# x kept in six buffers from load to residual, in a fused adaLN attention and expert kernel

## What was changed

x has one tile with six buffers, loaded once per batch and read by the first norm and by the residual. The load of batch n waits for the residual of batch n - 6. SyncE's slot is reordered: x, then the second gate, then the first gate of batch k + 2 (it was k + 3). The payload has five buffers in place of four. W1 is loaded into the place of its low part and split there, in place. The last two slots of SyncE come ahead of the loads of the first expert rows. On VectorE the first routing step (`choose(before2, 0)`) comes after the fourth row maximum instead of before it. The rest is renaming: slots are plain numbers.

```diff
-PAYLOADS = 4
+PAYLOADS = 5
+X_TILES = 6
...
-        w1_raw = sb("w1_raw", [P, E * F])
...
-        x_raw = sb("x_raw", [P, 2, J, H])
-        x_res = sb("x_res", [P, 2, J, H])
+        x_tile = sb("x_tile", [P, X_TILES, J, H])
...
             def load_x(b):
-                wait_apart(sp, xn_ready, b.n - 1)
-                sp.dma_start(x_raw[:, b.p:b.p + 1, :, :]...).then_inc(x_loaded[b.p], 16)
-            def load_x_again(b):
-                wait_apart(sp, x1_ready, J * (b.n - 1))
-                sp.dma_start(x_res[:, b.p:b.p + 1, :, :]...).then_inc(x_res_loaded[b.p], 16)
+                wait(sp, x1_ready, J * (b.n - X_TILES + 1))
+                sp.dma_start(x_tile[:, b.x:b.x + 1, :, :]...).then_inc(x_loaded[b.x], 16)
...
-            load_gate1(batch_at(0, 0))
-            def slot(i, k):
-                load_x(batch_at(i, k + 4))
-                load_gate1(batch_at(i, k + 3))
-                load_gate2(batch_at(i, k))
-                load_x_again(batch_at(i, k + 1))
-                    sp.dma_start(w1_raw[:]..., W1...).then_inc(w1_loaded, 16)
+            def slot(k):
+                load_x(batch_at(k + 4))
+                load_gate2(batch_at(k))
+                load_gate1(batch_at(k + 2))
+                    sp.dma_start(w1_parts[:, :, 1, :].bitcast(F32), W1...).then_inc(w1_loaded, 16)
...
+            for k in range(B - 2, B):
+                slot(k)
             for n in range(PAYLOADS):
                 sp.wait_ge(scattered[n], ...)
             sp.wait_ge(early_ready, 1)
             for t in range(RING):
                 load_early(t)
-            for k in range(B - 2, B):
-                slot(0, k)
...
             def residual(b, j):
-                    dve.wait_ge(x_res_loaded[b.p], 16 * (b.h + 1))
-                                               x_res[:, b.p, j, :], ALU.mult, ALU.add)
+                                               x_tile[:, b.x, j, :], ALU.mult, ALU.add)
...
                 split_q(after)
-                choose(before2, 0)
...
                 find_max(now, 3)
+                choose(before2, 0)
                 invert_den(now, 0)
...
             def split_w1_lo(e):
-                nc.gpsimd.tensor_sub(w1_parts[:, e, 1, :], w1_raw[:, at], w1_parts[:, e, 0, :].bitcast(F32))
+                nc.gpsimd.tensor_sub(w1_parts[:, e, 1, :], w1_parts[:, e, 1, :].bitcast(F32),
+                                     w1_parts[:, e, 0, :].bitcast(F32))
```

More of the change, by code:

```diff
@@ L15, with batch_at @@
 EPS = 1e-5
-PAYLOADS = 4
[L19 to L24, removed]
+PAYLOADS = 5
+X_TILES = 6
+Batch = namedtuple("Batch", "n p h q r x xr")
+def batch_at(n):
+    return Batch(n, n % 2, n // 2, n % PAYLOADS, n // PAYLOADS, n % X_TILES, n // X_TILES)
 def adaln_block(nc, x_in, Wq, bq, Wr, br, W1, W2, c_in, wmod, out):
@@ L208, in adaln_block @@
         s_pad0 = sem("s_pad0")
-        x_loaded = [sem(f"x_loaded{n}") for n in range(2)]
-        x_res_loaded = [sem(f"x_res_loaded{n}") for n in range(2)]
+        x_loaded = [sem(f"x_loaded{n}") for n in range(X_TILES)]
         gate1_loaded = [sem(f"gate1_loaded{n}") for n in range(2)]
@@ L296, in real, with attention_slots @@
         def real(b):
-            return not isinstance(b.n, int) or 0 <= b.n < B
-        def attention_slots(eng, slot):
+            return 0 <= b.n < B
+        def attention_slots(slot):
             for k in range(-2, B):
-                slot(0, k)
+                slot(k)
         FFN_FROM, FFN_TO = EARLY // RING, (TILES - 2) // RING
@@ L325, in row @@
             def row(b):
-                return slice(b.n, b.n + 1) if isinstance(b.n, int) else bass.ds(b.n, 1)
+                return slice(b.n, b.n + 1)
             def load_x(b):
@@ L330, in load_x @@
                     return
-                wait_apart(sp, xn_ready, b.n - 1)
-                sp.dma_start(x_raw[:, b.p:b.p + 1, :, :].rearrange("p b j h -> p b (j h)"),
+                wait(sp, x1_ready, J * (b.n - X_TILES + 1))
+                sp.dma_start(x_tile[:, b.x:b.x + 1, :, :].rearrange("p b j h -> p b (j h)"),
                              x_view[row(b)].rearrange("b p f -> p b f")
-                             ).then_inc(x_loaded[b.p], 16)
-            def load_x_again(b):
-                if not real(b):
-                    return
-                wait_apart(sp, x1_ready, J * (b.n - 1))
-                sp.dma_start(x_res[:, b.p:b.p + 1, :, :].rearrange("p b j h -> p b (j h)"),
-                             x_view[row(b)].rearrange("b p f -> p b f")
-                             ).then_inc(x_res_loaded[b.p], 16)
+                             ).then_inc(x_loaded[b.x], 16)
             def load_gate1(b):
@@ L346, in load_gate1 @@
                     return
-                wait_apart(sp, v_ready, b.n - 1)
+                wait(sp, v_ready, b.n - 1)
                 sp.dma_start(gate1[:, b.p:b.p + 1, :], gates_dram[row(b), 0:H].unsqueeze(0).to_broadcast([P, 1, H])
@@ L361, in _ @@
             for n in range(2):
-                load_x(batch_at(0, n))
+                load_x(batch_at(n))
             sp.wait_ge(s_mod, 1)
@@ L366, in _ @@
             sp.wait_ge(s_mod_dram, 16)
-            load_gate1(batch_at(0, 0))
-            def slot(i, k):
-                load_x(batch_at(i, k + 4))
-                load_gate1(batch_at(i, k + 3))
-                load_gate2(batch_at(i, k))
-                load_x_again(batch_at(i, k + 1))
-                if isinstance(i, int) and k == -1:
-                    sp.dma_start(w1_raw[:].rearrange("h (e f) -> h e f", f=F), W1.rearrange("e h f -> h e f")
+            def slot(k):
+                load_x(batch_at(k + 4))
+                load_gate2(batch_at(k))
+                load_gate1(batch_at(k + 2))
+                if k == -1:
+                    sp.dma_start(w1_parts[:, :, 1, :].bitcast(F32), W1.rearrange("e h f -> h e f")
                                  ).then_inc(w1_loaded, 16)
-                if isinstance(i, int) and k == B - 6:
+                if k == B - 6:
                     sp.dma_start(w2_sb[:].rearrange("p (e k h) -> p e k h", e=E, k=KF),
@@ L456, in flip_xn @@
                 pe.wait_ge(xn_ready, b.n + 1)
-                if isinstance(b.n, int) and b.n == 0:
+                if b.n == 0:
                     pe.wait_ge(s_dve0, 6)
@@ L525, in flip_xn2 @@
                 pe.wait_ge(xn2_ready, b.n + 1)
-                if not isinstance(b.n, int) or b.n > 0:
+                if b.n > 0:
                     pe.wait_ge(place_link, 3 * (b.n - 1) + 1)
@@ L560, in places @@
                 pe.wait_ge(h2_ready, b.n + 1)
-                if isinstance(b.n, int) and b.n == EARLY_AFTER:
+                if b.n == EARLY_AFTER:
                     nc.tensor.matmul(side[0][:, J * E:J * E + E], ones[:], seen[:], start=True, stop=True)
@@ L622, in down, with slot @@
                 last.then_inc(down_done, 1)
-            def slot(i, k):
-                before2, before, now, after, after2 = (batch_at(i, k + d) for d in range(-2, 3))
-                ending = isinstance(i, int) and k == B - 1
+            def slot(k):
+                before2, before, now, after, after2 = (batch_at(k + d) for d in range(-2, 3))
+                ending = k == B - 1
                 score(now, 1)
@@ L651, in slot @@
                 flip_xn2(before)
-            attention_slots(pe, slot)
+            attention_slots(slot)
             def ffn_slot(i, k):
@@ L658, in ffn_slot @@
                 down(i, k)
-            last_but_one, last_one = batch_at(0, B - 2), batch_at(0, B - 1)
+            last_but_one, last_one = batch_at(B - 2), batch_at(B - 1)
             mix(last_one, 3)
@@ L698, in normalize1 @@
                 act.wait_ge(offset1_ready, b.n + 1)
-                act.wait_ge(x_loaded[b.p], 16 * (b.h + 1))
+                act.wait_ge(x_loaded[b.x], 16 * (b.xr + 1))
                 wait(act, xn_flipped, b.n)
                 for j in range(J):
-                    last = nc.scalar.activation(xn[:, j, :], x_raw[:, b.p, j, :], ACT.Identity,
+                    last = nc.scalar.activation(xn[:, j, :], x_tile[:, b.x, j, :], ACT.Identity,
                                                 bias=offset1[:, b.p, j:j + 1], scale=rstd1[:, b.p, j:j + 1])
@@ L710, in input_t @@
                 act.wait_ge(xn_flipped, b.n + 1)
-                if isinstance(b.n, int) and b.n == 0:
+                if b.n == 0:
                     act.wait_ge(s_dve0, 6)
                 wait(act, q_projected, b.n)
-                col = slice(b.n, b.n + 1) if isinstance(b.n, int) else bass.ds(b.n, 1)
+                col = slice(b.n, b.n + 1)
                 nc.scalar.activation(h_t[:], side[1][:], ACT.Identity, bias=shift1[:, col],
@@ L775, in split_w1_hi @@
                 act.wait_ge(w1_loaded, 16)
-                at = slice(e * F, (e + 1) * F)
-                nc.scalar.activation(w1_parts[:, e, 0, :], w1_raw[:, at], ACT.Copy).then_inc(w1_half, 1)
```

(49 more changed lines are left out.)

## The computation

```python
h = layernorm(x) * (1 + ca) + sa
Q = h @ Wq + bq                       # K = V = Q
x = x + ga * softmax(Q @ Q.T / sqrt(128)) @ Q
h = layernorm(x) * (1 + cb) + sb
route = sigmoid(h @ Wr + br)          # one expert for each token, the argmax
y = gelu(h @ W1[e]) @ W2[e] * max(route)
x = x + gb * y
```

## Baseline

| | before |
|---|---|
| median of 3 runs | 397.24 us |
| the profiled execution, own time | 396.02 us |
| its span in the trace | 393.9 us |
| TensorE clock granted, of full | 0.97 |
| TensorE busy (weight load) | 87% (79%) |
| VectorE, ScalarE, GpSimd busy | 71%, 59%, 51% |
| DMA | 54.76 MB, mean 139 GB/s |

### Its profile

How to read it: one execution, slowest core, us unless ns; L and a number is a source line. 1 busy time by engine, 2 the same in 40 slices (tenths; PEclk the granted TensorE clock), 3 DMA queues, 4 the chain that set the end, 5 groups by cost and what they waited for, 6 DMA issues and landing times.

```text
span 393.9 us, 8889 instructions
## 1 busy us (share of the span) xinstructions
PE 343.3 (87%) x2641; PEld 312.1 (79%) x2641; DVE 281.0 (71%) x1097; ACT 230.6 (59%) x484; POOL 200.1 (51%) x231
## 2 busy tenths in 40 slices
PE   3799998998899989978988988498899999999960
PEld 2486887897788777867867888497799999999960
DVE  5478896888778877767887875467777777777730
ACT  3587896678677877667675665343344444454410
POOL 4017653663365335624623557544666565666661
PEclk9999998999999999989999999799999999999995
DMA  3272225335733444385478424369655555554200
GB/s 102 81 265 59 88 57 157 123 88 130 156 133 94 136 145 132 91 305 156 118 189 274 144 81 138 113 210 304 179 161 156 142 157 148 153 158 152 74 11 0
DMA packets 37908, 54.76 MB, mean 139 GB/s; under 512 B 4800, under 2 KB 27491, under 8 KB 37872
## 3 DMA queue, kind: packets, MB, share of 16 engines
q1 hardware_dynamic: 30704, 37.32, 34.9%
q0 software_dynamic: 6592, 16.92, 11.3%
q10 hardware_dynamic: 576, 0.07, 0.1%
HBM read 33.80 MB, written 21.42 MB: 140 GB/s over the span
## 4 chain that ended last, share of the span: by engine, by line
PE 38%; DMA 16%; DVE 15%; issue 6%; ACT 5%; SPq 2%; another core or an unknown queue 2%; DVEq 1%; POOL 0%; POOLq 0%; ACTq 0%
DMA x_res<-in_L_attn_inputs_dram 16%; PE mixed L619 15%; DVE row_max L928 2%; PE scores L602 2%; PE scores L601 2%; PE side L581 2%; PE mixed L518 2%; PE scores L603 2%; DVE xn L972 2%; PE flipped L602 2%; PE flipped L601 2%; PE flipped L603 2%; ACT xn L702 2%; DVE payload L948 1%
## 5 line engine op out<-in xcount | busy, mean ns | idle before, releaser
L1338 POOL DMA_INDIRECT sorted_rows<-payload,slots x64 | 64.3, 1005 | 100.2 <-DVE slots L1036 85.6
L1366 POOL DMA_INDIRECT out_dram<-y_out,tokens x78 | 81.9, 1050 | 53.1 <-DVE y_out L1083 28.9
L619 PE MATMUL mixed<-down_slot,hidden 128*128 128x128 f32 x624 | 77.9, 279 | 3.8 <-ACT hidden L795 3.5
L619 PEld LDWEIGHTS mixed<-down_slot,hidden 128*128 128x128 f32 x624 | 74.4, 195 | 4.6 <-ACT hidden L795 4.0
L518 PE MATMUL mixed<-v_sb,probs_t 128*128 128x128 f32 x512 | 69.8, 280 | 0.4 <-DVE payload L948 0.4
L741 ACT ACTIVATE probs<-scores,row_max 128x512 f32<-128x512 f32 x64 | 44.0, 688 | 40.7 <-DVE row_max L928 39.7
L518 PEld LDWEIGHTS mixed<-v_sb,probs_t 128*128 128x128 f32 x512 | 62.9, 194 | 0.8 <-ACT probs_t L749 0.7
L928 DVE TENSOR_REDUCE row_max<-scores 128x1 f32<-128x512 f32 x64 | 44.0, 687 | 14.9 <-PE scores L495 14.9
L749 ACT ACTIVATE probs_t<-flipped 128x512 f32<-128x512 f32 x64 | 37.9, 594 | 11.6 <-remote 11.5
L785 ACT ACTIVATE f_hi<-side 128x256 fp32r<-128x256 f32 x39 | 15.0, 385 | 49.3 <-PE side L581 34.9
L1053 DVE CAST up_slot<-w_parts 128x1024 fp32r x39 | 27.2, 697 | 21.7 <-issue 14.2
(11 more groups left out here) (162 smaller groups left out, 774.5 us busy)
## 6 DMA issues: line engine op xcount, KB each, us to landing
rows<-sorted_rows SPq DMA_DIRECT2D x39, 388.0 KB
x_raw<-in_L_attn_inputs_dram SPq DMA_DIRECT2D x16, 256.0 KB
x_res<-in_L_attn_inputs_dram SPq DMA_DIRECT2D x16, 256.0 KB
payload<-stored_gates SPq DMA_DIRECT2D x16, 256.0 KB
sorted_rows<-pad_rows SPq DMA_DIRECT2D x9, 388.0 KB
w_raw<-in_L_ffn_W_dram SPq DMA_DIRECT2D x1, 2048.0 KB, 8.9
out_dram<-y_out,tokens POOLq DMA_INDIRECT x78
gate<-stored_gates SPq DMA_DIRECT2D x16, 64.0 KB
```

Source lines behind the costliest of these rows:

```text
L619: last = nc.tensor.matmul(mixed[k % 2][:, u * H:(u + 1) * H], hidden[:, k % 2, f, u * P:(u + 1) * P], down_slot[:, k % 3, f, :], start=(f ...
L1338: nc.gpsimd.indirect_dma_start(rows_dram, bass.IndirectOffsetOnAxis(ap=slots[:, c:c + 1], axis=0), payload[:, b.q, j, :], None).then_inc(s ...
L1366: nc.gpsimd.indirect_dma_start(out_rows, bass.IndirectOffsetOnAxis(ap=tokens[:, k % RING, u:u + 1], axis=0), y_out[:, k % RING, u, :], Non ...
```

## Expected

TensorE was taken to bound the attention slots, idling mostly on mask (11.4 us). Of that and a little more, 9 us were counted as saved after lost VectorE slack: 397.2 less 9 is 388 us, range 383 to 394.

## Timing with the edit

New time over old: 0.948, so faster.

| | before | after |
|---|---|---|
| median of the timed runs | 397.04 us (10) | 375.65 us (10) |
| ratio to before | | 0.948, 95% interval 0.943 to 0.953 |
| the profiled execution, its span | 393.9 us | 372.9 us |
| TensorE clock granted, of full | 0.97 | 0.978 |
| moved by DMA | 54.76 MB | 50.56 MB |

The account below looks back on a forecast made before the run.

Parts of the forecast that it names:

- both sources: VectorE, slot at 101 us: removing the second x load starts the residual at about 102.3, not 103.49; earlier maximum, up to 0.8 us.
- I count 9 us: Attention slots: net saving forecast from TensorE's 11.4 us wait for mask, after some comes back through VectorE's lower slack.
- the 11.4 us and a little in the first and last slots: TensorE's wait for mask, 11 waits, taken to bound what reaches TensorE from VectorE's x wait (12.7 us) and the maximum.
- some comes back: VectorE, busy 20.8 of 27 us, would have less slack for the maxima, leaving a saving of 9 us.
- the expert stage from 288 us on: After the attention slots: TensorE is full there, so the change does not touch it.
- The rival: Start, 12 to 17 us: W1's earlier 2 MB load delays gate and x tiles; 397, or 399 with slower expert turn; slower 0.05.

## Looking back

### Why the prediction was right in its direction and wrong in its size

**The main cause.** The loads of x for the residual came too late by the fixed order on SyncE: each was issued last of four, behind a wait for a late step of the slot before, and landed some 9 us later (133.05 to 142.24 in one slot). With it an attention slot took 12.7 to 14.8 us, 13.6 on average. The other part is a maximum on VectorE that stood behind a wait for the router. With the second load only moved to the front of SyncE's slot, the kernel took 386.3 us against 396.3; with the maximum ahead of the routing step as well, 378.8 us. The whole change took 375.65 us. Loading x only once was not needed for 17.5 of these 21 us. Whether the issue's earlier moment counts, or its place ahead of the other three loads, the runs don't separate; and the last 3.1 us weren't taken apart.

**Right: both sources.** The prediction read from one slot that VectorE waited 1.19 us for x and held the fourth maximum back by 0.8 us for the router's exponential. The run with only VectorE's order changed took 391.9 us and the one with only the load moved 386.3 us, so both are real. That the two together exceed TensorE's wait for mask (the routing result that it needs from VectorE) was right too: it fell from 11.4 us (50 to 215 us) to 0.7 us (50 to 200 us).

**Wrong: the term "I count 9 us".** The prediction took "the 11.4 us and a little in the first and last slots" as a bound on what can reach TensorE, and took something off for lost slack. The twelve slots gave 20.35 us, nearly twice the bound. Its own figures for a slot, 13.2 us of which TensorE works 12, would have allowed 1.2 us in each of twelve, 14.4 us. Three things were mis-sized:

- The bound was one row of TensorE's waits. Cut at its first matmul on mask, TensorE idled 14.3 us in these slots (163.13 less 148.80 busy) and 1.1 us after, so 13.2 us came from idle time alone.
- The slot of 13.2 us came from three slots; the mean of the twelve is 13.6 us. And "TensorE works about 12" of it is busy time, as if what is busy were work. The same matmuls (1094 and 1093 records) were busy 148.8 us before and 142.0 us after; with both moves 144.5 us, at a clock of 1.00 like the kernel after. Some 6.8 us of the gain came out of time that counted as busy. The Trainium skill, Perfetto Trace Analysis, section "Tensor Engine Instruction (MATMUL, LD_WEIGHTS)", says that the end of a matmul is estimated by the profiler and not observed; and its section "Identifying the Most-Contended Engine" calls matmul busy share a poor measure of headroom. The 6.8 us agree with that.
- About half of those 6.8 us is the clock. The kernel before has two stretches at half clock in these slots. Here is the first, in steps of 1 us (step, its length, then the busy time of TensorE, weight loads, VectorE, ScalarE and GpSimd, then the clock):

```profile
63.00:64.00 1.00, 0.46 (x5) 0.22 (x2) 0.58 (x4) 1.00 (x4) 0.00 (x0) 1.00 0.73 283
64.00:65.00 1.00, 0.00 (x0) 0.00 (x0) 1.00 (x6) 0.23 (x1) 0.00 (x0) 1.00 0.36 132
65.00:66.00 1.00, 0.79 (x11) 0.80 (x12) 1.00 (x5) 0.00 (x0) 0.00 (x0) 1.00 0.58 95
66.00:67.00 1.00, 1.00 (x9) 0.96 (x8) 1.00 (x6) 0.71 (x3) 0.00 (x0) 0.67 0.66 223
67.00:68.00 1.00, 1.00 (x7) 1.00 (x5) 0.93 (x6) 1.00 (x3) 0.00 (x0) 0.50 0.40 89
68.00:69.00 1.00, 1.00 (x4) 0.81 (x4) 0.17 (x2) 0.98 (x2) 0.62 (x1) 0.50 0.23 55
69.00:70.00 1.00, 1.00 (x7) 0.80 (x6) 0.48 (x1) 0.02 (x1) 0.69 (x2) 0.63 0.23 43
70.00:71.00 1.00, 1.00 (x11) 1.00 (x10) 0.97 (x5) 0.75 (x3) 0.70 (x1) 1.00 0.23 51
```

TensorE waited for mask until 65.21 us, 1.75 us by its wait, and from 66 us its clock stood at the lower level (1.2 GHz, 0.50) and was back at 2.4 GHz by 70 us. The shortfall of the four steps, 0.33, 0.50, 0.50 and 0.37, is 1.7 us; a second one of the same size follows the wait of 2.52 us that ends at 171.92. These were the two longest waits for mask; as an estimate from the shortfalls they cost 3.4 us together, and in the kernel after the clock is 1.00 through all twelve slots. That late mask waits brought the clock down is read from their place in the trace and is not shown, and their length alone doesn't decide: with only VectorE's order changed, TensorE waited 2.09 us for mask until 182.63 and the clock stayed at 1.00, while with only the load moved it fell to 0.50 after two waits close together of 1.24 and 0.54 us (until 188.07 and 189.27). The Trainium skill, TensorE: Matmul & The Clock Gate, section "What's actually happening", has the array's clock follow how busy TensorE has lately been, between these two levels; the falls in these traces agree, and the wait of 2.09 us without one doesn't show it.

**Wrong: "some comes back".** The prediction expected VectorE to have less slack for the row maxima, and went from 11.4 us and a little down to 9 for it. ScalarE's wait for them fell instead, from 28.3 us (50 to 215 us) to 7.6 us (50 to 192 us). VectorE was not short of time before; it stood in waits at the wrong places, and without them its order runs ahead of TensorE, which is now 99% busy in the slots (141.37 of 142.77 us).

**What was overlooked.** A view that pointed to more was at hand: the chain of waits put 16% of the span on the landing of the residual's x, in seven of the twelve slots, while the prediction priced it by one engine's idle time. A transfer on the chain, ordered by a step of the slot before, is a loop, and taking it away lets the slot shrink until the next limit, here TensorE's. From the trace before, that limit could be put at 12.4 us at most (149.19 busy over 12 slots), so 1.2 us a slot and some 14 us in all. Only the kernel after shows that it is lower, 11.8 us (141.37 over 12); by that figure twelve slots of 13.6 us had 21.8 us to give, and 20.35 came.

**Not touched, as said.** The time behind the slots is 181.33 us after and 180.64 before; the prediction had the expert stage from 288 us on unchanged. The rival, that the earlier load of the weights W1, 2 MB, would hold up the first gate and x tiles, did not happen: the first two v_sb come at 16.19 and 25.27 us, before at 16.29 and 25.45, though W1 is issued at 14.29 instead of 17.90 us.

### What to carry to other kernels

When a transfer shows on the chain of waits once per round, ask which step of the round before had to be over before it was issued; if the answer is a late one, price the removal by the round's next limit and not by the wait seen in front of the transfer. Moving a load forward in its queue's order can bring much of the gain of keeping the tile (10.0 us here alone, 17.5 of 21 us with the other line), and is a one-line trial. On an engine that runs in order, an instruction that waits for another engine belongs behind the ones whose data is already there.

### What the runs showed of the hardware that was not expected

A wait of TensorE of 1.75 us, after steps of 1 us in which it was fully busy, was followed by a stretch at half clock from about 66.3 to 69.7 us, whose cost of 1.7 us, an estimate from the granted clock, is as much as the wait itself. The length of the wait doesn't tell: one of 2.09 us in another of these kernels was followed by none, and two of 1.24 and 0.54 us were.

The busy time of the same 1093 matmuls differed by 2.5 us between two kernels that both had the full clock (144.5 us with both moves, 142.0 us after). Delays too short to be listed as waits can hide in TensorE's busy spans. In the kernel before, a scores matmul starts at 212.52 us with a listed length of 0.40 us, and the next matmul starts 0.42 us after it, at 212.94; in the kernel after, the same two start 0.24 us apart (192.28 and 192.52), under the listed length of 0.39 us. So 0.18 us of delay shows as busy.

A load of 256 KB that was issued right behind three others of 256, 64 and 256 KB took 8.4 to 9.6 us from issue to landing on the chain of the kernel before; the x loads of the same size in the kernel after took 3.1 us at the median (2.6 to 11.9).
